# Preparing expert weights at the end of the attention stage instead of in its first eight steps

## What was changed

The folding and splitting of all experts leaves slots -3 to 4. Two folds are issued in the last slot and six after the count product; each expert has its own PSUM bank (seven banks, the eighth expert reuses the first), and the staging buffer holds all weights at once. The buffers for the loaded rows and for the results of the expert stage become views of the staging buffer, so that the row loads wait for the last split. The factor WS moves from the copies of W1 into the fold matrix. b1 is added as two fp16 products with a selecting matrix, instead of an fp32 product; b2 comes by a broadcasting DMA and is scaled where it is used. W @ a is computed by VectorE from a broadcast `a`, after the first root calculation; the fold matrix is made by GpSimd, from slot 1 on. The load of the second input block stands behind five small loads.

```diff
@@ sync
             load_x(0)
-            load_x(1)
-            (eight small loads; then the loop over 2 * E loads, each waiting for w_lo n - 3)
+            for dst, src in [adj_i, w_gnn, a_rep (broadcast), wr, br_rep (broadcast)]:
+                sp.dma_start(dst, src).then_inc(s_w_rows, 16)
+            for i in range(1, 4):
+                load_x(i)
+            for dst, src in [ln_g, ln_b, b1, b2_rep (broadcast)]:
+                sp.dma_start(dst, src).then_inc(s_late_rows, 16)
+            for e in range(E):
+                sp.dma_start(w_stage[:, 2 * e, :], W1[e]).then_inc(s_w_staged, 16)
+                sp.dma_start(w_stage[:, 2 * e + 1, :]..., W2[e]...).then_inc(s_w_staged, 16)
...
+            sp.wait_ge(s_w_lo, 2 * E)          # ahead of the first load of rows
@@ scalar, in the slot
-                if isinstance(s, int) and 0 <= s + 3 < E:
-                    e = s + 3
-                    act.wait_ge(s_w_fold_ps, e + 1)
-                    act.activation(w1h[:, e * H:(e + 1) * H], ps_w, ACT.Copy, scale=WS).then_inc(s_w_hi, 1)
-                    act.wait_ge(s_w_staged, 16 * (2 * e + 2))
-                    act.activation(w2h[:, e * H:(e + 1) * H], w_stage[:, e % 2 * 2 + 1, :], ACT.Copy, scale=WS).then_inc(s_w_hi, 1)
@@ scalar, after the slots
+            for e in range(E):
+                v = slice(e * H, (e + 1) * H)
+                act.wait_ge(s_w_fold_ps, e + 1)
+                act.copy(w1h[:, v], ps_w(e)).then_inc(s_w_hi, 1)
+                act.activation(w2h[:, v], w_stage[:, 2 * e + 1, :], ACT.Copy, scale=WS).then_inc(s_w_hi, 1)
@@ vector
-            (ahead of the slots: mask, cols, w_fold, w_gnnT, wa, the reps, b2_rep; in the slot: two splits)
+                if isinstance(s, int) and s == -3:
+                    gnn_constants()
+                if isinstance(s, int) and s == 1:
+                    expert_constants()
...
             dve.tensor_copy(tabs[:, TABW:2 * TABW], ef[0:1, :]).then_inc(s_tab, 1)
+            for e in range(E):
+                v = slice(e * H, (e + 1) * H)
+                dve.wait_ge(s_w_hi, 2 * e + 1)
+                dve.tensor_tensor(w1l[:, v], ps_w(e), w1h[:, v], ALU.subtract).then_inc(s_w_lo, 1)
+                dve.wait_ge(s_w_hi, 2 * e + 2)
+                dve.scalar_tensor_tensor(w2l[:, v], w_stage[:, 2 * e + 1, :], WS, w2h[:, v],
+                                         ALU.mult, ALU.subtract).then_inc(s_w_lo, 1)
...
-                    dve.tensor_tensor(yw[:, r, :, :], ps_y(q), spread(b2_rep[:, bass.ds(e * D, D)], [128, TC, D], 1),
-                                      ALU.add).then_inc(s_y_sum, 1)
+                    dve.scalar_tensor_tensor(yw[:, r, :, :], spread(b2_rep[:, bass.ds(e * D, D)], [128, TC, D], 1), WS,
+                                             ps_y(q), ALU.mult, ALU.add).then_inc(s_y_sum, 1)
@@ tensor
+            def fold_weights(e):
+                pe.wait_ge(s_w_staged, 16 * 2 * E)
+                pe.wait_ge(s_fold, 2)
+                pe.wait_ge(s_b1_l, 1)
+                (waits until the attention stage has read the bank)
+                if e >= 7:
+                    pe.wait_ge(s_w_lo, 2 * (e - 7) + 1)
+                pe.matmul(ps_w(e), w_fold[:, e, :], w_stage[:, 2 * e, :], start=True, stop=False)
+                pe.matmul(ps_w(e), b1_sel[:, e, :], b1_h[:, :], start=False, stop=False)
+                pe.matmul(ps_w(e), b1_sel[:, e, :], b1_l[:, :], start=False, stop=True).then_inc(s_w_fold_ps, 1)
...
-                if isinstance(s, int) and 0 <= s + 3 < E:
-                    (waits)
-                    pe.matmul(ps_w, w_fold[:, e, :], w_stage[:, e % 2 * 2, :], start=True, stop=False)
-                    pe.matmul(ps_w, last_row[:, :], b1_row[:, e % 2, :], start=False, stop=True).then_inc(s_w_fold_ps, 1)
+                if isinstance(s, int) and s == NG + 2:
+                    fold_weights(0)
+                    fold_weights(1)
...
             pe.matmul(ps[:, 7, 0:E], ones_b[:, :], seen_b[:, :], start=True, stop=True).then_inc(s_cnt_ps, 1)
+            for e in range(2, E):
+                fold_weights(e)
             pe.wait_ge(s_tab, 1)
+            pe.wait_ge(s_w_lo, 2 * E)
```

More of the change, by code:

```diff
@@ L68, in program @@
         ps_r = ps[:, 7, 0:BLK * E].rearrange("p (b e) -> p b e", e=E)
-        ps_w = ps[:, 7, :]
         ident = sb("ident", [128, 128])
@@ L87, in program @@
         w_gnn = sb("w_gnn", [128, 128])
-        w_gnnT = sb("w_gnnT", [128, 128])
-        small_rows = sb("small_rows", [18, 128])
-        cols = sb("cols", [128, 18])
+        a_rep = sb("a_rep", [128, 2, 128])
+        w_a = sb("w_a", [128, 2, 128])
+        small_rows = sb("small_rows", [16, 128])
+        cols = sb("cols", [128, 16])
         fold = sb("fold", [128, 128])
-        last_row = sb("last_row", [1, 128])
-        b1_row = sb("b1_row", [1, 2, H])
+        b1_f = sb("b1_f", [E, H])
+        b1_h = sb("b1_h", [E, H], F16)
+        b1_l = sb("b1_l", [E, H], F16)
+        b1_sel = sb("b1_sel", [E, E, 128], F16)
         wa = sb("wa", [128, 2])
@@ L97, in program @@
         wr = sb("wr", [128, E])
-        br_row = sb("br_row", [1, E])
         br_rep = sb("br_rep", [128, E])
-        ones_row = sb("ones_row", [1, 128])
         w_fold = sb("w_fold", [128, E, 128])
-        w_stage = sb("w_stage", [128, 4, H])
+        w_stage = sb("w_stage", [128, 2 * E, H])
         w1h = sb("w1h", [128, E * H], F16)
@@ L106, in program @@
         w2l = sb("w2l", [128, E * H], F16)
-        b2_f = sb("b2_f", [1, E * D])
         b2_rep = sb("b2_rep", [128, E * D])
@@ L159, in program @@
         meta_in = sb("meta_in", [128, RB, TC, META], I32)
-        rT = sb("rT", [128, RB, 2, TP], F16)
-        yw = sb("yw", [128, YB, TC, D])
+        rT = w_stage[:, 0:RB, :].bitcast(F16).rearrange("p k (a t) -> p k a t", a=2)
+        yw = w_stage[:, RB:RB + YB, :].rearrange("p k (c d) -> p k c d", c=TC)
         w_sel = sb("w_sel", [128, RB, TC])
@@ L170, in program @@
         s_cols = sem("s_cols")
-        s_wT_T = sem("s_wT_T")
-        s_wT = sem("s_wT")
-        s_wa_mm = sem("s_wa_mm")
+        s_late_rows = sem("s_late_rows")
+        s_w_a = sem("s_w_a")
         s_wa = sem("s_wa")
@@ L179, in program @@
         s_w_lo = sem("s_w_lo")
-        s_b1_in = [sem(f"s_b1_in{n}") for n in range(2)]
+        s_b1_h = sem("s_b1_h")
+        s_b1_l = sem("s_b1_l")
         s_w_fold_ps = sem("s_w_fold_ps")
         s_fold = sem("s_fold")
-        s_b2_ps = sem("s_b2_ps")
-        s_b2_rep = sem("s_b2_rep")
         s_y_sum = sem("s_y_sum")
@@ L317, in tile, with ps_w @@
             return not isinstance(t, int) or 0 <= t < NT
+        def ps_w(e):
+            return ps[:, e % 7, :]
         ps_up = ps[:, 2:6, :]
@@ L357, in _ @@
             load_x(0)
-            load_x(1)
[L359 to L363, removed]
-                sp.dma_start(dst, src).then_inc(s_w_rows, 16)
[L366 to L379, removed]
+            for dst, src in [(adj_i[:, :], adj), (w_gnn[:, :], W),
+                             (a_rep[:, :, :].rearrange("p r d -> p (r d)"),
+                              a.rearrange("p o -> o p").to_broadcast([128, 2 * 128])),
+                             (wr[:, :], Wr), (br_rep[:, :], br.rearrange("(o e) -> o e", o=1).to_broadcast([128, E]))]:
+                sp.dma_start(dst, src).then_inc(s_w_rows, 16)
+            for i in range(1, 4):
+                load_x(i)
+            for dst, src in [(small_rows[0:8, :], ln_g), (small_rows[8:16, :], ln_b), (b1_f[:, :], b1),
+                             (b2_rep[:, :], b2.rearrange("(o e) d -> o (e d)", o=1).to_broadcast([128, E * D]))]:
+                sp.dma_start(dst, src).then_inc(s_late_rows, 16)
+            for e in range(E):
+                sp.dma_start(w_stage[:, 2 * e, :], W1[e]).then_inc(s_w_staged, 16)
+                sp.dma_start(w_stage[:, 2 * e + 1, :].rearrange("p (c d) -> p c d", c=HC),
+                             W2[e].rearrange("(c p) d -> p c d", p=128)).then_inc(s_w_staged, 16)
             with sp.Fori(4, B // CB) as i:
@@ L437, in _ @@
         def _(pool):
-            for t, v in ((ident, 0.0), (tri_b, 1.0), (ones_b, 1.0), (ones_row, 1.0),
-                         (seen, 0.0), (zero8, 0.0), (last_row, 0.0)):
+            for t, v in ((ident, 0.0), (tri_b, 1.0), (ones_b, 1.0),
+                         (seen, 0.0), (zero8, 0.0)):
                 pool.memset(t[:, :], v).then_inc(s_const, 1)
+            pool.memset(b1_sel[:, :, :], 0.0).then_inc(s_const, 1)
             pool.memset(pad[:, 0:D], 0).then_inc(s_const, 1)
@@ L447, in _ @@
             pool.iota(iota_i[:, 2 * E:], pattern=[[1, TABW]], base=0, channel_multiplier=0).then_inc(s_const, 1)
-            pool.wait_ge(s_const, 14)
+            pool.wait_ge(s_const, 13)
             pool.affine_select(out=ident[:, :], in_=ident[:, :], compare_op=ALU.not_equal, fill=1.0, base=0,
@@ L453, in _ @@
                                pattern=[[1, 128]], channel_multiplier=-1).then_inc(s_const, 1)
```

(82 more changed lines are left out.)

## What the kernel has to compute

```python
x = x + gnn(layernorm(x))      # B = N = D = 128
#   Wh = h @ W; e = leaky_relu(Wh @ a1 + (Wh @ a2)^T); mask by adj; softmax
#   elu(attention @ Wh)
x = x + moe(layernorm(x))      # E = 8, H = 512, top 2
#   logits = xt @ Wr + br      (router sees the input without layer norm)
#   xe = xn * ln_g[e] + ln_b[e]
#   y[e] = gelu(xe @ W1[e] + b1[e]) @ W2[e] + b2[e]
#   out = sum of the two chosen y, weighted by softmax over the two
```

## Where the time went without the edit

| what | value |
|---|---|
| time, median of 3 (lowest to highest) | 930.91 us (930.22 to 938.82) |
| profiled execution: its time, its span | 938.03 us, 936.3 us |
| busy: TensorE, VectorE, ScalarE, GpSimd | 73%, 73%, 59%, 59% |
| 50 to 90 us: busy of TensorE, VectorE in 40 us | 33.63 us, 31.23 us |
| 200 to 400 us: busy of TensorE, VectorE, GpSimd | 144.08, 169.83, 135.54 us, granted TensorE clock 0.85 |
| 440 to 460 us: busy of TensorE, VectorE, GpSimd | 0.00, 4.87, 15.12 us, granted TensorE clock 0.50 |

### Profiler output for the unedited kernel

The page is one execution under the profiler, slowest core; times in us unless marked ns, Lnnn a source line. Parts: engine busy times, 40 slices in busy tenths (PEclk is TensorE's granted clock), DMA queues, the critical chain, the costliest instruction groups (busy, mean ns, idle before and its releaser), DMA issues.

```text
span 936.3 us, 21671 instructions
## 1 busy us (share of the span) xinstructions
PE 683.2 (73%) x5967; PEld 511.1 (55%) x5968; DVE 682.2 (73%) x2337; ACT 549.0 (59%) x1023; POOL 552.3 (59%) x564
## 2 busy tenths in 40 slices
PE   4788777767676767851089999999999999993000
PEld 1456566656565656741057777777777777772000
DVE  3368988888788888897057778777777777773790
ACT  0468766667566756731067777777777777771000
POOL 1000667766756676677617777777777777777000
PEclk9999977788878887855589999999999999997555
DMA  3223551111111111111534444444444444441999
GB/s 96 68 68 89 152 160 51 48 45 47 49 40 50 44 50 44 47 53 52 154 65 93 107 88 97 97 97 97 87 108 89 102 94 97 99 95 32 375 412 288
DMA packets 175998, 94.23 MB, mean 101 GB/s; under 512 B 122910, under 2 KB 164661, under 8 KB 173897
## 3 DMA queue, kind: packets, MB, share of 16 engines
q1 hardware_dynamic: 142024, 51.17, 22.4%
q0 software_dynamic: 17280, 34.13, 11.7%
q10 hardware_dynamic: 16640, 8.39, 3.0%
HBM read 30.11 MB, written 46.74 MB: 82 GB/s over the span
## 4 chain that ended last, share of the span: by engine, by line
issue 28%; POOL 22%; PE 16%; DVE 12%; ACT 11%; DMA 4%; POOLq 1%; ACTq 1%; SPq 0%; DVEq 0%
POOL y_d L481 20%; ACT arena L551 4%; PE ps L1023 4%; ACT arena L540 3%; PE ps L954 3%; POOL rows_d L471 3%; PE ps L978 2%; PE ps L980 2%; ACT arena L496 2%; DMA w2h<-y_d 2%; DVE x L805 1%; DVE arena L742 1%; PE ps L969 1%; PE ps L968 1%; DVE x L930 1%
## 5 line engine op out<-in xcount | busy, mean ns | idle before, releaser
L471 POOL DMA_INDIRECT rows_d<-row_out,idx x256 | 256.3, 1001 | 204.5 <-issue 203.9
L481 POOL DMA_INDIRECT y_d<-yw,y_idx x284 | 293.2, 1032 | 108.2 <-issue 86.0
L575 ACT ACTIVATE arena<-ps 128x1024 f32<-128x1024 f32 x142 | 144.9, 1020 | 106.6 <-PE ps L1071 105.5
L1084 PE MATMUL ps<-w2h,arena 128*128 x2272 | 198.9, 219 | 2.3 <-DVE arena L908 2.2
L1084 PE MATMUL ps<-w2l,arena 128*128 x1136 | 194.6, 219 | 0.0
L1084 PEld LDWEIGHTS ps<-w2h,arena 128*128 128x128 f16 x2272 | 176.0, 98 | 19.9 <-issue 3.5
L908 DVE TENSOR_TENSOR arena<-arena 128x1024 f16<-128x1024 f32 x142 | 168.3, 1221 | 12.8 <-ACT arena L579 12.7
L579 ACT CAST arena<-arena 128x1024 f16<-128x1024 f32 x142 | 148.5, 1046 | 8.3
L1069 PE MATMUL ps<-rT,w1h 128*128 128x512 f16 x284 | 108.7, 383 | 36.2 <-DMA rT<-rows_d 34.9
L954 PE MATMUL ps<-ident,arena 128*128 128x128 f32 x384 | 73.8, 325 | 61.5 <-ACT arena L551 29.5
L1084 PEld LDWEIGHTS ps<-w2l,arena 128*128 128x128 f16 x1136 | 110.9, 98 | 0.1
(11 more groups left out here) (176 smaller groups left out, 1147.0 us busy)
## 6 DMA issues: line engine op xcount, KB each, us to landing
x<-in_x_dram SPq DMA_DIRECT2D x16, 512.0 KB
out_dram<-x ACTq DMA_DIRECT2D x16, 512.0 KB, 6.3
y_d<-yw,y_idx POOLq DMA_INDIRECT x284
w_stage<-in_L_ffn_W_dram SPq DMA_DIRECT2D x16, 256.0 KB, 2.7
rows_d<-row_out,idx POOLq DMA_INDIRECT x256, 2.4
w1h<-y_d SPq DMA_DIRECT2D x4, 1024.0 KB, 7.5
w1l<-y_d SPq DMA_DIRECT2D x4, 1024.0 KB, 7.7
w2h<-y_d SPq DMA_DIRECT2D x4, 1024.0 KB, 7.8
```

The source lines that it names most:

```text
L471: pool.indirect_dma_start(rows_d[:, :], bass.IndirectOffsetOnAxis(ap=idx[:, kg, n:n + 1], axis=0), row_out[:, kg, n % GB, :], None).then_i ...
L481: pool.indirect_dma_start(y_d[:, :], bass.IndirectOffsetOnAxis(ap=y_idx[:, k, c:c + 1], axis=0), yw[:, k % YB, c, :], None, bounds_check=P ...
L575: act.activation(hid(q)[:, v, :], ps_up[:, v, :], ACT.Gelu, scale=1.0 / WS).then_inc(s_gelu, 1)
L1084: last = pe.matmul(ps_y(q)[:, n, :], part(q)[:, c, n * 128:(n + 1) * 128], w[:, v], start=c == 0 and m == 0, stop=c == HC - 1 and m == 2)
```

## On the chip

Change in run time: -2.5%.

The changed kernel takes 908.84 us (median of 4 runs, 907.06 to 910.53) against 931.78 us (4 runs, 930.22 to 938.82): a ratio of 0.9752, 95% interval 0.9716 to 0.9789, so 22.9 us less, and faster beyond doubt. Its profiled execution took 910.53 us and has a span of 908.8 us; that this is nearly the figure of the median is chance.

What follows compares the result with a forecast made beforehand. Bounds: the attention stage's head, its steady steps and GpSimd's scatters at its end. Head gain 15 + 7.4 + 9.5 - 6 = 26 us, end loss 1: 930.9 - 26 + 1 = 906 us, range 895 to 919.

Steps and rivals of the forecast that it cites:

- The early start: Head of the attention stage: first statistics start at about 4.7 us instead of 19.05, and the first normalisation earlier; 15 us won.
- The folds out of the head: Head: each expert's fold, two fp32 matmuls, leaves the chain; 7.4 us won in two steps, 9.5 in five later ones.
- two steps at the slow TensorE speed: Head, two further steps: a fold's two fp32 matmuls, 1.71 + 2.00 us in each, leave the chain; 7.4 us won together.
- The five later steps: Head, five later steps: about half of the matmul pair, 1.9 us, saved in each; 9.5 us won before the 6 us loss.
- the 6 us: Head, those later steps: taken back, as fewer matmuls may keep TensorE slow for longer and VectorE is nearly full.
- The preparation is hidden at the end: End of attention stage: 21 us of folds and 11 us of splits finish beside GpSimd's scatters; loss nothing or 1 to 2 us.
- a count product 3 us late: End of attention stage: count product slips about 3 us behind the first two folds; tables ready at 448.5 us, not 445.5.
- The steady slots and the expert stage: Steady steps neither lose nor gain, their work unchanged; in the expert stage only one VectorE instruction replaced, on the same operands.

## Afterwards

### Why the prediction was right

Forecast were 906 us, 895 to 919; measured 908.84. The main cause of the gain of 22.9 us is that the attention stage starts 14.1 us earlier, as its first statistics no longer stand behind the making of the constants (they start at 4.79 us, and at 19.05 in the first trace of the kernel before); its head is also 6.3 us shorter, and the work that was taken out of it costs next to nothing where it now stands. The slots are told apart by the instruction that finishes a norm's scale and bias in each of them. Against the kernel before in an execution of ordinary length (span 929.0 us), the changed kernel's profiled execution (908.8 us) is shorter by 14.1 us from the start to the first such instruction, in slot -3 (22.95 to 8.82), 6.3 us from there to slot 5 (83.0 to 76.7), -0.3 us in the steady slots (309.2 to 309.4), -0.2 us from the last slot to the first row load (44.2 to 44.4), and 0.3 us in the expert stage (469.7 to 469.4), 20.2 us in all, within the interval of the measurement.

- **The early start: foretold 15 us, measured 14.1 us, and shown.** With nothing changed but that VectorE waited until 19.57 us for its first statistics, the changed kernel took 924.15 us, 15.3 us more. The slots after it keep the delay: the last one came 15.4 us later too. The prediction also counted on ScalarE's copies of the first expert's weights leaving the place ahead of the first norm. The copies are gone, but a table load of 1.28 us, which before was done at 0.79 us while ScalarE waited, now stands between the first norm's scale and bias (8.82 us) and the norm itself (10.36 us). Before, in the execution of 929.0 us, the norm started at 24.21 us, so there the lead is 13.9 us, 1.1 less than the 15.
- **The folds out of the head: the direction shown, one term mis-sized.** With the early start kept and the folds put back in slots -1 to 6 the kernel took 918.51 us, 9.7 us more, and its last slot came 7.3 us later; a variant with one fp32 product for b1 took 914.02 us, 5.2 more, with the last slot 6.3 us later. So the folds cost time in the head, and how much is known only as 5 to 10 us. The prediction priced two steps at the slow TensorE speed, 7.4 us, from a single trace. That trace was of a slow head: its two steps from slot -2 to slot 0 took 32.7 us, those of a second execution of the same kernel 25.2, and of the changed kernel 23.1, so what the change wins there is 9.6 us against the one and 2.1 against the other, beside 7.4 forecast. The step that failed is that a product's duration in one execution was taken for the kernel's: the same b1 product took 2.07 us there and 1.12 us in the other, at the same place in the program.
- **The five later steps: foretold 9.5 less 6, that is 3.5 us, measured 4.1 us** (53.1 us before, 49.0 after from slot 0 to slot 5). That the two parts come out right together is partly luck, as neither was measured alone, and the 6 us were put down without rows. Their reason, that with fewer products TensorE is slow for longer, is borne out in these steps. The busy times of TensorE, its weight loads, VectorE, ScalarE and GpSimd, then the granted clock, the DMA share and GB/s, of the second execution before and of the changed kernel:

```profile
52.86:105.94 53.08, 42.99 (x269) 30.99 (x268) 47.52 (x229) 42.05 (x117) 11.27 (x12) 1.00 0.37 104
36.60:85.56 48.96, 37.53 (x226) 30.54 (x227) 44.60 (x222) 36.54 (x107) 13.25 (x13) 0.86 0.42 125
```

TensorE has 5.5 us less to do, at a clock of 0.86 and not 1.00; with the folds back in the head it was 0.93. What the clock cost was not measured alone. Another part of the loss has a place: the step from slot 1 to slot 2 took 10.4 us where before it took 9.8, as the late constants stand in it, and one of them took 2.27 us beside GpSimd's making of the fold matrix.
- **The preparation is hidden at the end: right, and shown within the spread of the runs.** Foretold were folds of 21 us, a count product 3 us late, splits of 11 us, and a loss of 1 us. Measured were 23.9 us (405.0 to 428.9), 3.3 us (it starts 3.6 us behind VectorE's cast of its operand, before 0.3), 10.2 us, and a loss of 0.2 us. A fold took 2.96 us where 2.61 were priced, since its fp32 product held TensorE for 2.00 us and not 1.71. With the preparation left out altogether and the weights set to zero the kernel took 909.63 us, and from the last slot to the first row load 44.3 us against 44.4. The scatters, one each 1.26 us, are the chain there, so 7 us lay between the last split (430.8) and the last scatter's landing (438.0). A chain that the prediction did not follow to its end had less room: the stores that fill up the expert regions wait for the tables, and the last of them landed at 436.7 us, 1.3 us before the scatter; before it was 4.6.
- **The steady slots and the expert stage: no difference, as foretold.** Slot 5 to the last slot took 309.2 and 309.4 us in two executions before and 309.4 after; with the late start it took 309.2. In two kernels whose slots are the same code, one that issued each fp32 fold product at the end twice and the one without the preparation, it was 306.5 and 310.9. So this stretch alone varies by some 4 us between executions of equal code.

### What to carry to other kernels

Find the stretch in which some engine, here GpSimd with its scatters, works through a backlog alone; setup that the next stage needs, and the present one doesn't, is free there if every chain beside it ends sooner, and here the tables with the stores behind them are the closer chain, with 1.3 us of room where the splits have 7. Check it by leaving the setup out: if the time stays, it is hidden. Where the pipeline fills, each microsecond on its chain counts in full, since the steady slots never make it up. And before the duration of a matmul from one trace goes into a sum, look at a second execution, as TensorE may have had its other speed there.

### What the runs showed that was not expected

**A busy TensorE at half speed.** In the stretch from 410 to 420 us TensorE was busy all 10 us in the changed kernel and stayed at a granted clock of 0.50; when each fp32 product of the folds was issued twice, it was at 0.98, after 8 us of the same row of folds, and the product took 1.10 instead of 2.08 us. Eight folds with single products took 23.9 us, eight with doubled ones 23.6 us (402.1 to 425.7). Which mix of products brings the clock up was not tried further. The kernel before varied likewise in its head: by the duration of one product, TensorE had its full speed from about 31 us in one execution, and between 47 and 57 us in another. The Trainium skill, "TensorE: Matmul & The Clock Gate", section "The HAM clock gate (the "warmup" mystery)", says of the moment of the rise that it is "run-variable"; the two traces of the kernel before agree, with 7.6 us between them at slot 5.

**A small VectorE instruction held by GpSimd.** The timeline of the changed kernel in slot 1, and 12 us into the kernel with the folds in the head the same again (2.27 beside 2.00 us):

```profile
46.17 0.41 DVE L626 TENSOR_SCALAR b_h<-b_f 8x512 f16<-8x512 f32 x1
...
46.34 2.00 POOL L457 TENSOR_TENSOR w_fold<-fold,cols 128x1024 f32<-128x1024 f32 x1 [42.20 <-DVE cols L623]
46.61 2.27 DVE L628 SCALAR_TENSOR_TENSOR b_l<-b_f,b_h 8x512 f16<-8x512 f32 x1
```

VectorE's instruction with one input, 512 elements, took 0.41 us although GpSimd's began within it; the one with two inputs took 2.27 us, and ended 0.54 us after GpSimd's (48.88 against 48.34). A split with two inputs of the same 512 elements takes 0.67 us elsewhere in this kernel. The Trainium skill, "SBUF — State Buffer", section "SBUF: two separate sides", says that a VectorE instruction with two SBUF inputs and a GpSimd instruction that reads SBUF exclude each other for the whole instruction; the trace agrees, with 2.27 against 0.67 us.

**A misleading chain.** The chain of waits of the changed kernel gives half of its first 110 us to the loads of x, up to 72.9 us. They are a row of loads that each wait for the one before, and the statistics of slot 4 that the chain ties to the last of them need only the fifth of sixteen blocks. Of VectorE's idle time before the 196 statistics instructions of that line, a load of x ended 0.4 us, once, at the start.
